# Blanking copies moved from ahead of attention's batches to beside them, and thirteen weight and table loads behind the sixth batch

### Which function is being tuned?

```python
mod = (_silu(c) @ wmod).reshape(8, 6, 1, -1)
sa, ca, ga, sb, cb, gb = (mod[:, k] for k in range(6))
ga = (2 * (ga >= 0) - 1) * jnp.maximum(jnp.abs(ga), 0.25)   # gb likewise
h = _layernorm(x) * (1 + ca) + sa
x = x + ga * attn(h)          # softmax(Q K^T / sqrt(8)) V, then Wo
h = _layernorm(x) * (1 + cb) + sb
x = x + gb * ffn(h)

def attn(x, ...):
    Q, K, V = proj(Wq, bq), proj(Wk, bk), proj(Wv, bv)   # y.reshape(n, s, h, d).transpose(0, 2, 1, 3)
    ...
def ffn(x, ...):
    top_w, top_i = jax.lax.top_k(x @ gate_w + gate_b, 2)
    # out = sum over e of combine_e * (gelu(x @ w1[e] + b1[e]) @ w2[e] + b2[e]), plus the shared expert
```

### What does the change do?

The loop over the first six batches on the sync engine moves ahead of the thirteen loads. Each of its batches, after its store, also issues one eighth of the blanking. Behind the loop come the thirteen loads and the last two eighths, then as before the four 512 KB loads and the last two batches' stores. Bytes, waits of other engines and arithmetic stay as they were.

```diff
+        slot_parts, blank_parts = (a[0:SPARE].rearrange("(n r) e -> n r e", n=NB) for a in (scr["slots"], io["blank"]))
...
+            def batch(t, b, more=True):
+                if more:
+
+                    sp.wait_ge(xt_mm, 2 * t + 2)
+                    sp.dma_start(x[b][:, :, :], x_dram[t + 2]).then_inc(x_in[b], 16)
+                sp.wait_ge(norm_v, 2 * t + 2)
+                sp.dma_start(o_dram[t], out[b][:, :, :, :].rearrange("p h c d -> p h (c d)")).then_inc(stored[b], 16)
+                if more:
+
+                    sp.dma_start(slot_parts[t], blank_parts[t]).then_inc(blanked, 16)
+
+            with sp.Fori(0, NB // 2 - 1) as i:
+                for b in range(2):
+                    batch(2 * i + b, b)
 
             for name in ("turn_w", "upper", "token_ids", "ws1", "bs1T", "position"):
                 sp.dma_start(kept[name][:, :] if name != "token_ids" else flat(kept[name][:, :, :]), io[name]).then_inc(kept_in, 16)
...
             sp.dma_start(flat(kept["b1T"][:, :, :]), io["b1T"]).then_inc(kept_in, 16)
-            for i in range(8):
-                part = slice(i * SPARE // 8, (i + 1) * SPARE // 8)
-                sp.dma_start(scr["slots"][part], io["blank"][part]).then_inc(blanked, 16)
-
-            def batch(t, b, more=True):
-                if more:
-
-                    sp.wait_ge(xt_mm, 2 * t + 2)
-                    sp.dma_start(x[b][:, :, :], x_dram[t + 2]).then_inc(x_in[b], 16)
-                sp.wait_ge(norm_v, 2 * t + 2)
-                sp.dma_start(o_dram[t], out[b][:, :, :, :].rearrange("p h c d -> p h (c d)")).then_inc(stored[b], 16)
-
-            with sp.Fori(0, NB // 2 - 1) as i:
-                for b in range(2):
-                    batch(2 * i + b, b)
+            for part in range(NB - 2, NB):
+                sp.dma_start(slot_parts[part], blank_parts[part]).then_inc(blanked, 16)
             for b in range(2):
                 sp.wait_ge(stored[b], 16)
```

### What does the profiler show before the change?

The page is one execution under the profiler, slowest core; times in us unless marked ns, Lnnn a source line. Parts: engine busy times, 40 slices in busy tenths (PEclk is TensorE's granted clock), DMA queues, the critical chain, the costliest instruction groups (busy, mean ns, idle before and its releaser), DMA issues.

```text
span 882.1 us, 15473 instructions
## 1 busy us (share of the span) xinstructions
PE 767.3 (87%) x4923; PEld 669.4 (76%) x4923; DVE 628.7 (71%) x1187; ACT 364.1 (41%) x754; POOL 629.1 (71%) x422
## 2 busy tenths in 40 slices
PE   4289999999999999748898787899999999999773
PEld 3168888888888788637695655778999999998671
DVE  5329999999999999958578455224666666667882
ACT  4313323414142311128578152444555656565330
POOL 1686999999999999640373677775677765557881
PEclk9689999999999999869999998999999999999997
DMA  5861313131313142037052111122455554556694
GB/s 168 313 204 25 72 24 72 25 72 25 80 34 76 31 137 48 1 93 260 29 168 64 43 52 46 52 77 79 151 155 162 155 164 146 162 151 217 207 305 175
DMA packets 63466, 99.66 MB, mean 113 GB/s; under 512 B 26160, under 2 KB 36672, under 8 KB 63008
## 3 DMA queue, kind: packets, MB, share of 16 engines
q1 hardware_dynamic: 51584, 70.95, 26.4%
q0 software_dynamic: 10944, 26.23, 10.8%
q10 hardware_dynamic: 864, 1.57, 0.5%
HBM read 64.11 MB, written 35.67 MB: 113 GB/s over the span
## 4 chain that ended last, share of the span: by engine, by line
PE 40%; DVE 4%; ACT 4%; issue 3%; POOL 3%; DMA 1%; ACTq 0%; POOLq 0%; SPq 0%; DVEq 0%
PE ps L993 13%; PE ps L961 6%; PE ps L952 5%; PE ps L982 3%; PE ps L984 3%; PE ps L983 3%; POOL results_scratch L871 2%; PE ps L970 2%; ACT feed_space L1073 2%; PE ps L941 1%; PE ps L922 1%; PE ps L1001 1%; DMA results_scratch<-feed_space,feed_ex 1%; PE ps L914 1%; PE ps L932 1%
## 5 line engine op out<-in xcount | busy, mean ns | idle before, releaser
L227 POOL TENSOR_TENSOR attend_qk_prod<-attend_qkv 128x2048 f32<-128x2048 f32 x64 | 237.7, 3813 | 46.1 <-ACT attend_qkv L308 33.0
L574 PE MATMUL ps<-attend_qk_prod,ident 128*128 128x256 f32 x896 | 200.6, 384 | 17.3 <-DMA attend_qk_prod<-attend_qk_prod 17.3
L574 PEld LDWEIGHTS ps<-attend_qk_prod,ident 128*128 128x128 f32 x896 | 172.1, 193 | 42.2 <-DMA attend_qk_prod<-attend_qk_prod 17.7
L871 POOL DMA_INDIRECT results_scratch<-feed_space,feed_ex x142 | 142.4, 1003 | 78.4 <-DVE feed_space L1385 47.2
L857 POOL DMA_INDIRECT slots_scratch<-feed_h_rows,feed_slot x128 | 127.3, 995 | 92.0 <-DVE feed_slot L1290 53.7
L1103 ACT ACTIVATE feed_space<-ps,b 128x256 f32<-128x256 f32 x284 | 111.4, 474 | 122.6 <-PE ps L984 122.5
L427 DVE TENSOR_TENSOR attend_pv_prod_dve<-ps,attend_qkv 128x2048 f32<-128x2048 f32 x48 | 107.9, 2275 | 0.0
L434 DVE TENSOR_REDUCE attend_sums<-attend_pv_prod_dve 128x128 f32<-128x2048 f32 x48 | 107.7, 2271 | 0.0
L982 PE MATMUL ps<-feed_x_split,w_high 128*128 128x256 f32 x284 | 87.9, 310 | 8.6 <-issue 7.0
L993 PE MATMUL ps<-feed_w,feed_space 128*128 128x128 f32 x688 | 84.8, 277 | 2.2 <-issue 2.2
L308 ACT ACTIVATE attend_qkv<-ps 128x384 f32<-128x384 f32 x64 | 29.8, 484 | 136.0 <-PE ps L557 136.0
(11 more groups left out here) (228 smaller groups left out, 1320.9 us busy)
## 6 DMA issues: line engine op xcount, KB each, us to landing
feed_w<-in_w_parts SPq DMA_DIRECT2D x43, 256.0 KB
slots_scratch<-in_blank SPq DMA_DIRECT2D x8, 1153.8 KB, 19.0
feed_ex<-slots_scratch SPq DMA_DIRECT2D x71, 130.0 KB, 2.2
attend_qk_prod<-attend_qk_prod POOLq DMA_DIRECT2D x16, 512.0 KB, 4.5
mod_rows<-in_w_parts SPq DMA_DIRECT2D x28, 256.0 KB, 2.8
attend_x<-in_x SPq DMA_DIRECT2D x8, 512.0 KB, 5.1
o_scratch<-attend_out SPq DMA_DIRECT2D x8, 512.0 KB, 4.1
merged<-in_x SPq DMA_DIRECT2D x8, 512.0 KB, 4.0
```

Source lines behind the costliest of these rows:

```text
L227: nc.gpsimd.tensor_tensor(qk_prod[c % QK_RING][:, :, :, :], q.unsqueeze(3).to_broadcast([P, D, H, H]), kk.unsqueeze(2).to_broadcast([P, D, ...
L574: last = nc.tensor.matmul(score[g][:, j, :], ident[:, :], flat(qk_prod[c % QK_RING][:, d, :, :]), start=d == 0, stop=d == terms - 1)
L871: nc.gpsimd.indirect_dma_start(scr["results"], bass.IndirectOffsetOnAxis(ap=to(ex[m % RX])[:, q, :], axis=0), y[b][:, q, :], None).then_in ...
```

### What were the times without the change?

| what | value |
|---|---|
| median of three runs | 885.44 us (884.49 to 887.79) |
| time of the profiled execution | 883.99 us, span 882.1 us |
| `slots_scratch<-in_blank` | 8 copies of 1153.8 KB, median 19.0 us from issue to landing |
| PE idle ahead of L574 on the fold | 17.3 us, once |
| 106 to 150 us: busy PE, DVE, POOL | 42.59, 43.11, 42.84 of 44 us |
| 150 to 194 us: busy PE, DVE, POOL | 42.52, 43.05, 42.67 of 44 us |
| first matmul of `feed` (L914) | 385.79 us |

### What happened to the run time?

Run time went down by 1.2%.

| | before | after |
|---|---|---|
| median, us | 886.05 (884.49 to 887.79, 4 runs) | 875.80 (874.22 to 878.91, 4 runs) |
| ratio, 95% interval | | 0.9884 (0.9856 to 0.9913): faster by 1.2% |
| span of the profiled execution, us | 882.1 | 875.4 |
| `slots_scratch<-in_blank`, issue to landing, median us | 19.0 | 7.7 |
| first row maximum on DVE starts at, us | 59.37 | 43.19 |

What follows compares the result with a forecast made beforehand. DVE, busy 43.05 of 44 us, was taken to pace a batch, its start held by the late first fold. 16 us gained less 3 us lost gives -13 us: 885.4 becomes 872.4, predicted 872 us, range 865 to 880.

Steps and rivals of the forecast that it cites:

- The first row maximum 16 us earlier: Start, DVE waiting for PE's first sums: they end at about 43 us, against 59.32, so DVE starts 16 us earlier.
- The fold was to land at 28.4 us: First fold, at the start: with all eight blanking copies moved later, it should land about 28.4 us; PE had started at 44.08.
- the sums were to take 15.24 us as before: PE's sums of the first scores: all 56 records need some 15.24 us, ending at about 43 us from 28.4.
- That the gain would come from the fold: Start: PE waits for the first fold, 20.2 us to land against a 4.5 us median; moving the copies gains 16 us.
- That DVE would carry the gain through the batches: Attention batches: DVE, the pacing engine, starts 16 us sooner and keeps that gain through the batches.
- That a copy beside a batch costs nothing: Behind a batch's store: a copy of about 4.6 us is over before the next fold, so nothing is lost there.
- The forecast took 4.6 us for a copy: One blanking copy: about 4.6 us, estimated as 37 us for eight from the DMA load until 60 us.
- The rival that folds would run late in every batch: All sixteen folds late, each costing a microsecond or more beyond the gain: about 892 us; chance of slower 0.03.
- 3 us lost to the fold behind the sixth batch: Behind the sixth batch: the fold meets queued loads and copies, landing later than the 7.2 us PE gives; 3 us lost.
- forecast 8 to 14: Fold behind the sixth batch: its landing may grow from 4.5 to 8 to 14 us.
- The queue it met, put at 35 us: Behind the sixth batch: thirteen loads, two copies and four 512 KB loads queue up, some 35 us by estimate.

### Why was the prediction right?

The change was forecast to bring 885.4 us to 872 us; it measured 875.8 us against 886.05, and 878.3 against 885.3 in a second set of runs. The main cause is the one named: before, the first accumulating DMA ("fold", which adds half of a product tile to the other half) was issued at 23.88 us, in the middle of 9.2 MB of blanking copies, and landed after 20.2 us; PE stood for it 17.28 us and DVE, which paces the batches, 23.43 us. With the copies spread it lands in 4.8 us and PE stands for 2.77 us. The wait that was removed is worth about 14.5 us by the first store, and a second one that the change creates takes back 7. That leaves 7.4 us at the start of the second block where the forecast sum had 13 (the medians gained 10.3 us in one set and 7.0 in the other); the measured time lay inside the forecast range, 865 to 880 us, because the range was wide.

- **The first row maximum 16 us earlier.** It came 16.2 us earlier (59.37 to 43.19), as forecast, but two terms that were off cancelled, which is luck. The fold was to land at 28.4 us, and PE began at 30.79: the fold was issued 2.1 us later than before the change, since a load that both kernels issue at the same point landed at 9.24 and not at 7.15 us. And the sums were to take 15.24 us as before, and took 12.35: before the change, the granted clock had been 0.50 while PE stood. In the second trace of the change PE began at 28.33 us and took 14.04.
- **What was left of it.** At the second row maximum 14.56 us were left. PE's next 56 records began 7.59 us behind the first row maximum (6.99 before), and took 13.61 us (12.59 before). The 0.6 us are ACT's: its table load for the exponentials ran at 45.00 us, behind the activations that normalise the next batch's x. These wait for an offset that DVE finished only at 41.66 us, when POOL paused. In the second trace 15.8 us were left.
- **That the gain would come from the fold.** When only the first fold was let through ahead of the copies, which were then issued in one bulk from 30 us on, the first row maximum came at 44.10 us: the bulk does the first sums no harm. But the second fold then took 18.0 us, 6.7 us were left at the second row maximum, and the kernel took 881.0 us against 886.7. The gain needs the copies out of the way of both folds.
- **That DVE would carry the gain through the batches.** It did: 14.55 us at the first store and 14.54 at the sixth.
- **That a copy beside a batch costs nothing.** Confirmed: 162.14 us between the second and the sixth store against 162.13. The forecast took 4.6 us for a copy; one landed in 7.7 us (median), still well inside the 14.3 us until the next fold. Even two eighths beside a batch, some 2.3 MB, cost nothing. The rival that folds would run late in every batch fell with it.
- **The step that was mis-sized: 3 us lost to the fold behind the sixth batch.** It cost 7.1 us in one trace and 6.6 in the other. The fold landed in 11.8 us, inside the forecast 8 to 14, but the forecast took a middle value. (The queue it met, put at 35 us, was all but worked off at 320 us, 26 us behind its first issue.) PE stood 4.73 us for it, and what was left out altogether is the clock: it fell while PE stood, and the next 24 matmul records took 7.57 us and not 5.34. 4.73 + 2.23 = 7.0 us. In the other trace it was 3.65 + 2.83 = 6.5 us. With the same transfers held back until the last fold, every fold landed in at most 5.0 us, the second block began 15.0 us earlier than before the change, and the kernel took 871.2 us.
- **What in that queue costs it.** No one part of it. With the last two eighths of the blanking moved to earlier batches, and the thirteen loads left in that queue, the fold took 8.5 us, the loss was 1.7 us and the time 871.1 us. With the two eighths in that queue and the thirteen loads issued at the start, the fold took 9.7 us and the loss was 2.9 us. Taking out either removes more than half of the 7.1 us, so the two losses do not add up; the slow matmuls were absent in both of these traces (5.42 us for the 24 records).
- **What the loads' move was worth, which had no price in the forecast.** With the blanking spread but the thirteen loads left in front, the first fold took 8.9 us and the second row maximum came 3.9 us later, while the loss behind the sixth batch was 2.9 us in place of 7.1. The second block started at 378.06 us (378.40 and 376.67 in the two traces of the change), and the kernel took 878.9 us. Once the blanking is spread, moving the loads too about breaks even.

The granted clock around the late fold, with the change (columns: us, busy PE, PEld, DVE, ACT, POOL with instructions, granted clock, DMA share, GB/s):

```profile
308.00:314.00 6.00, 6.00 (x42) 4.95 (x40) 4.15 (x7) 2.59 (x5) 5.25 (x2) 1.00 0.97 359
314.00:318.80 4.80, 0.09 (x1) 0.02 (x1) 4.80 (x3) 0.49 (x1) 4.80 (x2) 0.75 1.02 356
318.80:326.40 7.60, 7.58 (x25) 6.35 (x26) 7.60 (x6) 0.00 (x0) 7.60 (x3) 0.71 0.19 75
```

and the same work with the transfers held back:

```profile
307.50:313.40 5.90, 5.90 (x42) 5.10 (x41) 4.04 (x6) 2.59 (x5) 5.13 (x2) 1.00 0.47 89
313.40:319.00 5.60, 5.60 (x29) 4.85 (x27) 5.60 (x4) 0.49 (x1) 5.60 (x2) 1.00 0.01 3
```

PE had been busy without a gap at 2.4 GHz (1.00) until it ran out of work; over the stand and the sums behind it the mean is 0.75 and 0.71, so part of them ran at 1.2 GHz. The DMA engines were full (0.97, then 1.02) until the fold landed. A shorter stand went either way: with the thirteen loads at the start, PE stood 2.64 us, the clock stayed at 1.00 and the 24 records took 5.42 us. With the same queue behind the sixth batch and one load of x moved at the start, PE stood 2.42 us, the mean clock over the records was 0.76 and they took 7.09 us. What decides between the two is open.

What also stays open: the second block, which nothing here touches, took 496.3 us before, 497.0 with the change and 500.2 in its second trace, and up to 501.5 in the others. A difference of up to 5 us between single traces can lie there, so the stages above were compared by their start times and not by spans.

### What carries over to other kernels?

Bulk copies that nobody needs for hundreds of microseconds belong where no short transfer is awaited: find, for each DMA that an engine waits on, its issue time and the slack until it is used, and place the bulk in the gaps between (here 14.3 us behind each store). Moving such work out of one gap is only half of it; check the place where the remainder lands by the same two numbers, and price a stand of PE together with the slow matmuls that may follow it (2.2 and 2.8 us behind stands of 4.73 and 3.65 us here), not with the stand alone.

### What did the runs show of the hardware?

A transfer on POOL's own queue is slowed by bulk on the sync engine's queue, but not put behind it: before the change the fold landed at 44.1 us, while the copies issued around it kept the DMA engines at a share of 0.90 until 60 us.

```profile
23.00:60.00 37.00, 19.49 (x74) 15.14 (x73) 8.98 (x3) 7.26 (x17) 24.74 (x12) 0.72 0.90 305
```

The Trainium skill ("DMA: Bandwidth & Descriptors", section on queues, rings and completion order) says that each DMA engine takes turns between its queues a packet at a time. The trace agrees: the fold took 20.2 us among copies that took 37 us in all, and 4.5 us alone.

A DVE instruction over 128x8 elements that computes the offset of a batch took 0.17 us at 13.22 us, before POOL's first product. For the next batch it took 12.66 us (29.00 to 41.66 us), and ended when POOL's row of products did (26.78 + 14.85 = 41.63 us); with POOL's pause at 35.91 us, before the change, it took 8.15 us and ended at 35.94. In the batches it took about 1.4 us, and that too is a wait: it ended about 0.03 us behind the end of the one product that POOL was at. Before the change (timeline, DVE and POOL):

```profile
84.03 3.66 POOL L227 TENSOR_TENSOR attend_qk_prod<-attend_qkv 128x2048 f32<-128x2048 f32 x1
...
86.35 1.36 DVE L394 SCALAR_TENSOR_TENSOR attend_offset<-attend_moment,attend_rstd 128x8 f32<-128x8 f32 x1
```

Both its inputs lie in SBUF, as do POOL's. The Trainium skill ("SBUF — State Buffer", section on its two separate sides) says that a DVE instruction with two SBUF inputs and a GpSimd one that reads SBUF exclude each other for a whole instruction. The batches agree (86.35 + 1.36 = 87.71 us, 84.03 + 3.66 = 87.69 us). At the start the wait covered three or four POOL instructions in a row, not one; why is open.
